# Moving work between VectorE, ScalarE and GpSimd in a gated attention and feed-forward block

**Profiler page.** The page is one execution under the profiler, slowest core; times in us unless marked ns, Lnnn a source line. Parts: engine busy times, 40 slices in busy tenths (PEclk is TensorE's granted clock), DMA queues, the critical chain, the costliest instruction groups (busy, mean ns, idle before and its releaser), DMA issues.

```text
span 335.6 us, 5667 instructions
## 1 busy us (share of the span) xinstructions
PE 309.6 (92%) x1842; PEld 273.7 (82%) x1842; DVE 251.4 (75%) x543; ACT 227.7 (68%) x424; POOL 125.4 (37%) x98
## 2 busy tenths in 40 slices
PE   7995959999999899989999899999999899999993
PEld 7774859878898789868898789978898788988892
DVE  4889994795849867696849958497767958497656
ACT  2880944858769494876768395785858587595961
POOL 3466910418231380516422190514604182312013
PEclk9998989999999999999999999999999999999999
DMA  7952025130004100031002200031001400010001
GB/s 252 384 181 62 0 70 170 62 130 11 1 2 125 63 0 0 8 117 62 0 0 95 93 0 0 0 125 63 0 0 42 136 10 0 0 63 3 0 2 63
DMA packets 15771, 20.10 MB, mean 60 GB/s; under 512 B 1936, under 2 KB 12688, under 8 KB 15760
## 3 DMA queue, kind: packets, MB, share of 16 engines
q1 hardware_dynamic: 15056, 19.04, 17.0%
q10 hardware_dynamic: 704, 0.93, 0.8%
HBM read 15.74 MB, written 4.22 MB: 59 GB/s over the span
## 4 chain that ended last, share of the span: by engine, by line
PE 39%; DVE 21%; ACT 18%; issue 16%; DMA 4%; DVEq 1%; SPq 0%; ACTq 0%
PE bank L750 39%; ACT r_hi L425 8%; ACT bank L426 7%; DVE g_lo L578 5%; DVE r_lo L656 2%; DVE x_stats L494 2%; DVE gw L689 2%; DMA row<-in_rows 2%; DVE gw L674 2%; DVE v L626 1%; DMA raw_qkv<-in_W1k 1%; ACT g_hi L400 1%; ACT bank L401 1%; DVE y L680 1%; DVE s L644 1%
## 5 line engine op out<-in xcount | busy, mean ns | idle before, releaser
L656 DVE TENSOR_TENSOR r_lo<-bank,r_hi 128x512 fp32r<-128x512 f32 x64 | 43.8, 689 | 28.0 <-ACT bank L426 28.0
L425 ACT ACTIVATE r_hi<-bank,col 128x512 fp32r<-128x512 f32 x64 | 46.8, 732 | 9.9 <-PE bank L750 9.9
L426 ACT ACTIVATE bank<-bank,col 128x512 f32<-128x512 f32 x64 | 45.3, 708 | 0.0
L328 POOL TENSOR_TENSOR o_rstd<-o_var,neg_half 128x2 f32<-128x2 f32 x16 | 11.3, 705 | 87.3 <-ACT o_var L448 87.2
L750 PE MATMUL bank<-w2q,r_lo 128*128 128x256 f32 x256 | 36.3, 285 | 7.6 <-DVE r_lo L656 7.6
L750 PE MATMUL bank<-xT_lo,w1q 128*128 128x512 f32 x128 | 40.7, 400 | 0.0
L750 PE MATMUL bank<-xT_hi,w1q 128*128 128x512 f32 x128 | 40.5, 399 | 0.0
L750 PEld LDWEIGHTS bank<-w2q,r_lo 128*128 128x128 f32 x256 | 32.6, 193 | 8.7 <-DVE r_lo L656 8.7
L309 POOL TENSOR_TENSOR y<-y,xn 128x512 f32<-128x512 f32 x14 | 23.8, 1702 | 35.6 <-DMA xn<-x_norm_rows 34.4
L750 PE MATMUL bank<-w2q,r_hi 128*128 128x256 f32 x256 | 35.4, 282 | 0.0
L400 ACT ACTIVATE g_hi<-bank,col 128x512 fp32r<-128x512 f32 x48 | 33.7, 702 | 2.0 <-PE bank L750 1.2
(11 more groups left out here) (125 smaller groups left out, 701.3 us busy)
## 6 DMA issues: line engine op xcount, KB each, us to landing
out<-x_all SPq DMA_DIRECT2D x15, 256.0 KB, 2.2
x_all<-in_x SPq DMA_DIRECT2D x7, 512.0 KB, 3.6
y<-in_x_t SPq DMA_DIRECT2D x7, 512.0 KB, 3.7
xn<-x_norm_rows SPq DMA_DIRECT2D x7, 512.0 KB, 3.5
x_all<-in_w1t SPq DMA_DIRECT2D x1, 1024.0 KB, 10.1
x_all<-in_w2t SPq DMA_DIRECT2D x1, 1024.0 KB, 12.6
row<-in_rows ACTq DMA_DIRECT2D x1, 512.0 KB, 7.4
x_all<-in_x SPq DMA_DIRECT2D x1, 256.0 KB, 3.1
```

The source lines that it names most:

```text
L328: nc.gpsimd.tensor_tensor(o_rstd[:, half], o_var[:, half], neg_half[:, half], ALU.pow).then_inc(o_rstd_made, 1)
L425: nc.scalar.activation(r["hi"][:, f], pre[:], ACT.Relu, bias=b1)
L426: nc.scalar.activation(pre[:], pre[:], ACT.Relu, bias=b1).then_inc(f1_whole, 1)
L656: nc.vector.tensor_tensor(r["lo"][:, f], bank[(AT_F1 + f) % BANKS][:], r["hi"][:, f].bitcast(FP32), ALU.subtract).then_inc(r_split, 1)
```

**Old kernel.**

| | before |
|---|---|
| median of three runs | 338.67 us (337.95 to 339.69) |
| profiled execution | 337.44 us, span 335.6 us |
| TensorE busy | 309.6 us (92%) |
| VectorE busy | 251.4 us (75%) |
| ScalarE busy | 227.7 us (68%) |
| GpSimd busy | 125.4 us (37%) |
| mean granted TensorE clock | 0.989 of full speed |
| chain that ended last, by engine | TensorE 39%, VectorE 21%, ScalarE 18%, issue 16% |

**Task.**

```python
xn = layernorm(x)                                   # no weight, no bias
q, k, v = (gelu(xn @ W1 + b1) @ W2 + b2             # exact gelu, one pair of weights each
           for each of q, k, v)
scores = tril(q @ k.T / sqrt(256 * 512))            # no softmax
s = layernorm(scores @ v) * ln_w + ln_b
Wq = clip(round(W / (mean(abs(W)) + 1e-5)), -1, 1)  # for W1 and W2 of the feed-forward
g = silu(relu(xn @ Wq1.T + b1) @ Wq2.T + b2)
out = x + s * g
```

**Patch.**

- The statistics of x are taken two batches ahead, by VectorE after the second feed-forward bias (Y1) and not between the second and the third low half of L1; GpSimd makes their reciprocal root at the end of its batch.
- The high half of the values (`v_hi`) is made by GpSimd, as a multiplication by ones, and not by ScalarE; in the first batch it stays on ScalarE.
- The last low half of F1 stands in front of the first scaling of the scores.
- First batch: the first-layer weights of the values are split by GpSimd and not by ScalarE and VectorE. VectorE sums the first feed-forward weight and ScalarE the second, after the activations of L1. VectorE splits e before it makes the thresholds and quantises; each threshold waits for its own sum alone; the second sum over partitions comes behind V. The second weight is quantised after six low halves of F1 and not after four. GpSimd normalises the next x partly after it has quantised its share.
- Last batch: the offset of the layer norm is added by VectorE and not by GpSimd, and the stage's finish of the first two tiles comes before the second feed-forward bias.
- VectorE and GpSimd have the batch before the last written out behind their loops.

```diff
--- before.py
+++ after.py
@@ -141,8 +141,9 @@
             sem("x_stats_made"), sem("x_var_made"), sem("x_rstd_made"), sem("xn_made"))
         x0_stats_made, x0_var_made, x0_rstd_made = (
             [sem(f"{n}{h}") for h in range(2)] for n in ("x0_stats_made", "x0_var_made", "x0_rstd_made"))
-        b2q_beside, wq_hi_made, wq_split, bias_read = (
-            sem("b2q_beside"), sem("wq_hi_made"), sem("wq_split"), sem("bias_read"))
+        b2q_beside, wq_hi_made, wq_split, wv_hi_made, wv_split, bias_read = (
+            sem("b2q_beside"), sem("wq_hi_made"), sem("wq_split"), sem("wv_hi_made"), sem("wv_split"),
+            sem("bias_read"))
         less_made, more_made, w2_rest_quantized = sem("less_made"), sem("more_made"), sem("w2_rest_quantized")
 
         xT_summed, l1_summed, f1_summed, z_summed, d_summed, v_summed, y_summed, s_summed, o_summed = (
@@ -274,6 +275,11 @@
             pool.wait_ge(wq_hi_made, 1)
             nc.gpsimd.tensor_tensor(w["lo"][:, 0], raw_qkv[:, 0], w["hi"][:, 0].bitcast(FP32),
                                     ALU.subtract).then_inc(wq_split, 1)
+            pool.wait_ge(qkv_loaded[2], 16)
+            nc.gpsimd.tensor_copy(w["hi"][:, 2], raw_qkv[:, 2]).then_inc(wv_hi_made, 1)
+            pool.wait_ge(wv_hi_made, 1)
+            nc.gpsimd.tensor_tensor(w["lo"][:, 2], raw_qkv[:, 2], w["hi"][:, 2].bitcast(FP32),
+                                    ALU.subtract).then_inc(wv_split, 1)
             x_rstd_of(1)
             pool.wait_ge(v_shift_made, CK + 1)
             for k in range(CK):
@@ -298,29 +304,42 @@
                 nc.gpsimd.tensor_tensor(w2q[:, rest], w2q[:, rest].bitcast(FP32), less,
                                         ALU.subtract).then_inc(w2_rest_quantized, 1)
 
-            def xT_normalise(b, after=None):
-
-                pool.wait_ge(xT_loaded, 16 * b)
-                pool.wait_ge(x_norm_loaded, 16 * b)
-                for k in range(CK):
-                    if after and k:
-                        pool.wait_ge(after, 1)
-                    half = xT32[:, k].rearrange("q (t p) -> q t p", t=TT)
-                    nc.gpsimd.tensor_tensor(half, half, x_mean_all, ALU.subtract).then_inc(xT_centred, 1)
-                    pool.wait_ge(xT_centred, CK * (b - 1) + k + 1)
-                    nc.gpsimd.tensor_tensor(half, half, x_rstd_all, ALU.mult).then_inc(xT_normalised, 1)
-
-            def batch(i, first=False, last=False):
+            def xT_centre(k):
+
+                half = xT32[:, k].rearrange("q (t p) -> q t p", t=TT)
+                nc.gpsimd.tensor_tensor(half, half, x_mean_all, ALU.subtract).then_inc(xT_centred, 1)
+
+            def xT_scale(b, k):
+
+                half = xT32[:, k].rearrange("q (t p) -> q t p", t=TT)
+                pool.wait_ge(xT_centred, CK * (b - 1) + k + 1)
+                nc.gpsimd.tensor_tensor(half, half, x_rstd_all, ALU.mult).then_inc(xT_normalised, 1)
+
+            def batch(i, first=False, second_last=False, last=False):
                 if not last:
-                    if not first:
-                        x_rstd_of(i + 1)
-                    xT_normalise(i + 1, w1_quantized if first else None)
-                if first:
+                    pool.wait_ge(xT_loaded, 16 * (i + 1))
+                    pool.wait_ge(x_norm_loaded, 16 * (i + 1))
+                if first:
+                    pool.wait_ge(w1_quantized, 1)
+                    xT_centre(0)
                     pool.wait_ge(w1_quantized, 2)
                     quantise_rest()
+                    pool.wait_ge(w2_quantized, 1)
+                elif not last:
+                    for k in range(CK):
+                        xT_centre(k)
+                        xT_scale(i + 1, k)
+                if not first:
+                    pool.wait_ge(v_read, 2 * i + 2)
+                    nc.gpsimd.tensor_tensor(v["hi"][:].rearrange("p t c -> p (t c)"), v32[:].rearrange("p t c -> p (t c)"),
+                                            ones[:, 0:1].broadcast_to((P, TT * C)), ALU.mult).then_inc(v_hi_made, 1)
                 pool.wait_ge(v_hi_made, i + 1)
                 nc.gpsimd.tensor_tensor(v["lo"][:], v32[:], v["hi"][:].bitcast(FP32),
                                         ALU.subtract).then_inc(v_split, 1)
+                if first:
+                    xT_scale(1, 0)
+                    xT_centre(1)
+                    xT_scale(1, 1)
 
                 def o_rstd_of(h):
                     half = slice(2 * h, 2 * h + 2)
@@ -335,14 +354,19 @@
                                             ALU.add).then_inc(s_made, 1)
 
                 o_rstd_of(0)
-                offset(0)
+                if not last:
+                    offset(0)
                 o_rstd_of(1)
-                offset(1)
+                if not last:
+                    offset(1)
+                    if not second_last:
+                        x_rstd_of(i + 2)
 
             pool.wait_ge(rows_loaded, 16)
             batch(0, first=True)
-            with pool.Fori(1, B - 1) as i:
+            with pool.Fori(1, B - 2) as i:
                 batch(i)
+            batch(B - 2, second_last=True)
             batch(B - 1, last=True)
 
         @block.scalar
@@ -359,10 +383,10 @@
                 act.wait_ge(qkv_loaded[raw], 16)
                 nc.scalar.copy(w["hi"][:, n], raw_qkv[:, raw]).then_inc(w_hi_made, 1)
 
-            def abs_sum1():
-                act.wait_ge(raw1_loaded, 16)
-                nc.scalar.activation(abs_out, raw1.rearrange("p a b -> p (a b)"), ACT.Abs,
-                                     accum_out=abs_sum[:, 0:1]).then_inc(abs1_summed, 1)
+            def abs_sum2():
+                act.wait_ge(raw2_loaded, 16)
+                nc.scalar.activation(abs_out, raw2.rearrange("p a b -> p (a b)"), ACT.Abs,
+                                     accum_out=abs_sum[:, 1:2]).then_inc(abs2_summed, 1)
 
             def v_shifts():
 
@@ -390,7 +414,6 @@
                 nc.scalar.copy(w["hi"][:, 3, n], FOLD[n][:, 0:C]).then_inc(fold_hi_made, 1)
 
             fold_hi(0)
-            weight_hi(2, 2)
 
             def batch(i, first=False, last=False):
                 for p, m in enumerate(ORDER):
@@ -402,30 +425,24 @@
                     if first and p == 1:
                         fold_hi(1)
                         v_shifts()
-                    if first and p == 2:
-                        abs_sum1()
-                if first:
+                if first:
+                    abs_sum2()
                     act.wait_ge(bias_read, 1)
                 for k in range(CK):
                     act.wait_ge(z_summed, 2 * i + k + 1)
                     nc.scalar.activation(z["hi"][:, k], bank[(AT_K + k) % BANKS][:], ACT.Identity,
                                          bias=z_bias[:, k:k + 1]).then_inc(z_hi_made, 1)
-                def v_hi():
-                    act.wait_ge(v_read, 2 * i + 2)
-                    nc.scalar.copy(v["hi"][:], v32[:]).then_inc(v_hi_made, 1)
-
-                if not first:
-                    v_hi()
                 for f in range(FT):
                     act.wait_ge(f1_summed, 8 * i + f + 1)
                     if first and f == 0:
-                        act.wait_ge(abs1_summed, 1)
+                        act.wait_ge(abs2_summed, 1)
                     b1 = col[:, COL_F1 + f:COL_F1 + f + 1]
                     pre = bank[(AT_F1 + f) % BANKS]
                     nc.scalar.activation(r["hi"][:, f], pre[:], ACT.Relu, bias=b1)
                     nc.scalar.activation(pre[:], pre[:], ACT.Relu, bias=b1).then_inc(f1_whole, 1)
                     if first and f == 3:
-                        v_hi()
+                        act.wait_ge(v_read, 2)
+                        nc.scalar.copy(v["hi"][:], v32[:]).then_inc(v_hi_made, 1)
                 for j in range(TT):
                     act.wait_ge(s_read, 4 * i + j + 1)
                     at = slice(S_AT[j], S_AT[j] + S_COLS[j])
@@ -520,7 +537,7 @@
 
             def thresholds(n):
 
-                dve.wait_ge(gamma_summed, 2)
+                dve.wait_ge(gamma_summed, n + 1)
                 nc.vector.tensor_scalar(thr[:, n:n + 1], GAMMA[n], 0.5 / (C * F), 0.5 * EPS,
                                         ALU.mult, ALU.add).then_inc(thr_made, 1)
                 nc.vector.tensor_scalar(neg_thr[:, n:n + 1], GAMMA[n], -0.5 / (C * F), -0.5 * EPS,
@@ -567,11 +584,10 @@
             nc.vector.tensor_copy(d_const[:], FOLD_D).then_inc(bias_read, 1)
             x_statistics(1, second=True)
             fold_lo(0)
-            split_weight(2, 2)
             dve.wait_ge(rows_loaded, 16)
             dve.wait_ge(cols_loaded, 16)
 
-            def batch(i, first=False, last=False):
+            def batch(i, first=False, second_last=False, last=False):
                 def g_lo(p):
                     m = ORDER[p]
                     dve.wait_ge(l1_whole, 6 * i + p + 1)
@@ -592,25 +608,23 @@
```

(46 more changed lines are left out.)

**Forecast.** TensorE was taken to bound the middle batches, busy 92% of the span, and VectorE part of the first. Savings of 5.5 + 2.5 + 2.5 + 1 = 11.5 us led from 338.67 to about 327.2 us, range 323 to 331.5.

**Effect.** The kernel now needs 5.6% less time.

The changed kernel takes 319.44 us (median of four runs, 318.54 to 320.86) where the kernel before takes 338.31 us (337.81 to 339.69): a ratio of 0.944, 95% interval 0.9393 to 0.9486. It is faster by 18.9 us.

The account below looks back on a forecast made before the run.

Parts of the forecast that it names:

- the forecast's two terms: Middle batches: statistics moved, 5.5 us over six waits of TensorE; copy of the values off ScalarE, 2.5 us in seven batches.
- the term for VectorE's stretch: First batch, last low half to feed-forward output: less idle time, weight splitting and score scaling on VectorE; 2.5 us saved.
- less GpSimd traffic: First batch, beside the quantisation: counted within the 2.5 us, with no size of its own.
- The statistics: Middle batches: six TensorE waits of about 0.95 us for the first layers' last low half nearly all go; 5.5 us.
- The wait before the feed-forward output: Seven batches: without the copy ahead of ScalarE's activations, some 0.4 us of each 0.53 us wait goes; 2.5 us.
- The last batch: Last batch: a GpSimd addition of 1.67 us becomes a shorter one on VectorE; about 1 us.
- The way to the slower side: Seven batches: GpSimd's extra copy slows VectorE's low halves by 2 us or more each; about 342 us, chance of slower 0.03.

Follow-up runs that it names:

- a kernel with the same first batch and no late start: The changed kernel with the high half of the values made by ScalarE in every batch, as before the change: 320.64 us, ratio 0.951 to the kernel before.

**Why the forecast had the sign right and the size wrong.**

The measured gain is 18.9 us, from 338.31 to 319.44 us, where 11.5 us were forecast. By the traces the gain has three parts. From the second batch to Y2 of the last one TensorE lost waits that VectorE and ScalarE caused: 8.8 us, 8.0 us forecast. In the first batch VectorE, which bounds it, was no longer slowed by GpSimd and had its own work reordered: 6.4 to 8.2 us, 2.5 us forecast. The tail gave 1.3 us, 1 us forecast. The first part came out near its forecast partly by luck: a middle batch gained 1.72 us up to Y0, where the forecast's two terms make about 1.3 us, and the second batch lost 0.4 us. The main cause of what was missed is in the first batch: while VectorE quantised the feed-forward weights, GpSimd's work stretched its instructions by 6.4 us. (L1 is the start of the first layers' products, F1 of the feed-forward layer's, Y0 to Y2 of the three groups of the feed-forward output; w1q and w2q are the quantised feed-forward weights, and e is the weighted sum of first-layer activations that the scores' bias needs.)

**The first batch: forecast 2.5 us, measured 6.4 us in the changed kernel's trace and 8.2 us in that of a kernel with the same first batch and no late start. This is the step that failed: in the term for VectorE's stretch, the lighter GpSimd traffic beside the quantisation was given next to nothing.** The forecast named the engine rightly (VectorE, from its last low half of L1 to the first feed-forward output) and listed an idle time of 0.70 us, half a microsecond of score scaling, one weight split, and "less GpSimd traffic" without a price. That traffic had a price in the trace of the kernel before. The pair of instructions that quantises one half of the first weight took 1.49 and 2.49 us with GpSimd working beside it, and 0.76 and 1.28 us when it did not. The subtraction that makes the low half of e took 1.89 us, and 0.69 us elsewhere. The pair for the second weight took 2.09 and 3.57 us, and takes 0.88 and 1.55 us in the changed kernel. The excess is 0.73 + 1.21 + 1.20 + 1.21 + 2.02 = 6.4 us, all of it on the engine that bounds the stretch, and the changed kernel has none of it. With GpSimd's new order alone, and VectorE's program untouched, the kernel took 333.48 us against 338.14 us: 4.7 us. With GpSimd's order put back in the changed kernel, four of these instructions took 6.25 us longer, TensorE waited 5.6 us ahead of the feed-forward output and not 2.1 us, and the kernel took 322.38 us.

The new order of VectorE's and ScalarE's own work brought a part too. With it, but with GpSimd's old order, the first feed-forward output (Y0) of the first batch started at 44.70 us, 3.2 us earlier than in the kernel before (47.93 us). GpSimd's order alone brought 4.0 us there (43.97 us). Both together brought 8.2 us (39.69 us), so GpSimd's order is worth 5.0 us when VectorE's is in place. That is more than the sum of the two alone, because each takes away instructions that the other leaves in contention: the split of e, put ahead of the quantisation, took 0.69 us and not 1.90 us, and the flags of the second weight, put two low halves later, 0.88 us and not 2.36 us.

How the two engines get in each other's way can be read off one place, in the kernel that has the changed kernel's first batch but the copy of the values on ScalarE. Here are VectorE's low halves of the scores (start, us, what) and then GpSimd's normalising, in that kernel's timelines:

```profile
41.10 1.83 DVE L664 TENSOR_TENSOR s_lo<-s,s_hi 128x512 fp32r<-128x512 f32 x1
...
43.37 1.38 DVE L664 TENSOR_TENSOR s_lo<-s,s_hi 128x384 fp32r<-128x384 f32 x1
```

```profile
40.84 1.54 POOL L316 TENSOR_TENSOR y<-y,xn 128x512 f32<-128x512 f32 x1
42.34 1.99 POOL L310 TENSOR_TENSOR y<-y,xn 128x512 f32<-128x512 f32 x1
```

The first subtraction started at 41.10 us, inside GpSimd's instruction, and ended at 42.93 us, 0.55 us after that one ended (42.38); the second ended at 44.75 us, 0.42 us after GpSimd's (44.33). Without GpSimd the same two take 0.69 and 0.54 us. In the kernel before it was the same: the low half of e (1.89 us, 0.69 us alone) ended 0.55 us after the GpSimd instruction it fell on, and w1q (2.49 us, 1.28 us alone) ended 1.09 us after its own. This is blocking rather than sharing: VectorE's instruction gets only 0.1 to 0.2 us of its own time done until GpSimd's is over. By the Trainium skill, "SBUF — State Buffer", section "SBUF: two separate sides", VectorE shares one of its port pairs with GpSimd, and that pair is an exclusive lock, taken for a whole instruction by whichever starts first; VectorE takes part in it when it runs in a two-port mode, or when it has two SBUF inputs and the GpSimd instruction reads SBUF. The traces agree on the whole instruction and on the two inputs: the subtractions for F1, one of whose inputs is PSUM, stay at 0.69 us while GpSimd works from 143.66 to 154.86 us of the changed kernel without a pause. The flags of the quantisation have one SBUF tensor as input and were slowed as well (1.49 us against 0.76 us); in which mode they ran no run shows.

These rows also show the price that the change pays. The normalising that left the quantisation now lies on the low halves of the scores (1.83, 1.38 and 1.82 us against 0.68, 0.54 and 0.73 us before, 3.1 us more). TensorE needs them only after three tiles of feed-forward output, but VectorE is late for what follows: in the changed kernel the chain runs from them to the low half of L1 in the second batch, for which TensorE waits 1.45 us. With GpSimd's order put back TensorE has no such wait, and the second batch takes 36.86 us and not 38.83 us. In the kernel with the copy on ScalarE the price is smaller: TensorE waits there 0.2 us, and L1 to Y0 takes 26.62 us in the second batch and 26.16 us in a middle one.

**The clock, not in the forecast: 1.1 us of the 6.4 us in the changed kernel's trace, and none of the 8.2 us.** In the kernel before, TensorE waited 3.8 and 3.9 us in the first batch, and behind each wait its granted clock was at the lower level. The windows of the kernel before (us; busy us of PE, PEld, DVE, ACT and POOL with their instructions; granted clock; share of DMA; GB/s):

```profile
31.00:34.50 3.50, 3.50 (x10) 2.71 (x9) 3.43 (x5) 1.24 (x2) 1.53 (x2) 0.51 0.00 0
...
48.00:51.00 3.00, 3.00 (x15) 3.00 (x16) 2.97 (x9) 1.52 (x4) 0.00 (x0) 0.53 0.33 96
```

The window behind the same wait in the changed kernel:

```profile
44.00:48.00 4.00, 4.00 (x36) 4.00 (x36) 3.96 (x6) 0.96 (x3) 3.92 (x3) 1.00 0.53 172
```

0.51 and 0.53 are nearly the lower level, 1.2 GHz of 2.4. Behind the first wait VectorE was the limit (3.43 of these 3.50 us busy), so what counts is the second. In the changed kernel, behind its wait of 2.1 us, the clock stayed up, and Y0 to the next L1 took 11.49 us against 12.58 us. In the kernel with the copy of the values back on ScalarE, behind a wait of 2.2 us, the window from 38 to 44 us gives 0.75, and Y0 to L1 took 12.62 us: no gain over the kernel before. With the statistics alone moved, the clock stayed up behind a wait of 3.0 us (1.00 from 48.7 to 52 us). So the clock fell behind a wait of 2.2 us in one trace and stayed up behind one of 3.0 us in another. The Trainium skill, "TensorE: Matmul & The Clock Gate", section "What's actually happening", describes these two levels and a fall after idling; the rows agree with the levels, and show that the fall varies from trace to trace.

**The statistics: forecast 5.5 us, measured 7.1 us alone.** The mechanism was as forecast: VectorE's statistics stood between two low halves that the product for the values needs, and with the statistics alone moved that wait vanished and the kernel took 331.02 us against 338.14 us. The new place cost nothing, as forecast: the statistics and their small steps took 162.47 to 164.67 us of a wait that had been 2.26 us long. The size was taken from the booked wait of TensorE, 0.95 us, and a batch gained 1.2 us, 7.2 us in six batches: here the time between two stages is a better measure than the booked idle time. Of the missing 0.25 us, 0.1 us lies in the first pair of products behind the wait (0.50 us, and 0.41 us without it); where the rest lies was not followed up.

**The wait before the feed-forward output: forecast 2.5 us in seven batches for the copy of the values, measured 1.9 us for the copy and 1.7 us for a second edit.** The wait is gone, but two edits share it. With the copy back on ScalarE a middle batch took 0.27 us longer from L1 to Y0 (26.16 us and not 25.89 us), where about 0.4 us was forecast, and seven batches make 1.9 us; the kernel took 320.64 us and not 319.44 us, a difference that the times alone do not settle. The reorder of the last low half ahead of the first score scaling is worth 0.24 us a batch, by two kernels whose middle batches differ only in that. The forecast had counted this reorder in the first batch alone.

**The last batch: forecast 1 us, measured 1.3 us in its tail.** From Y2 to the end the spans have 7.74 and 6.47 us. The same blocking is at work: in the kernel before, the last large addition to x took 1.63 us beside GpSimd's offset of 1.64 us; with the offset on VectorE it takes 0.69 us, and the offset itself 0.69 us.

**The way to the slower side, GpSimd's extra copy slowing VectorE's low halves, did not happen.** The low halves of F1, one of whose inputs is PSUM, took 0.69 us on average in both kernels; the argument against it, taken from the rows of the kernel before, held.

**What to carry to other kernels.**

Look for one instruction form that has two durations in a trace, and see what GpSimd does beside the long one: here the excess of five VectorE instructions was 6.4 us, and the stretch was bounded by VectorE. Move GpSimd's SBUF work beside VectorE's work on PSUM, where the subtractions for F1 kept their 0.69 us, or behind the point where TensorE is supplied. And price a wait of TensorE by the time between the starts of two stages, with and without it, rather than by the booked wait.

**What the runs showed of the hardware that was not expected.**

A VectorE instruction on SBUF that starts inside one of GpSimd's ends after it by nearly its own whole length: 0.42, 0.55 and 1.09 us after it for instructions that take 0.54, 0.69 and 1.28 us alone. GpSimd pays too: with its order put back its normalising instructions took 2.50, 2.26 and 2.52 us beside the quantisation, and 1.66 to 1.73 us in a middle batch of the changed kernel. And in the profiled run of the changed kernel TensorE's products from about 6 to 14.6 us took up to twice as long as in the kernel before (1.95 us against 1.13 us for the transposes), while the records give a granted clock of 1.00 there; this cost 1.6 us at the start, and no run tells why.
